# A second batch's key chain ahead of the first scores, early loads on two queues, and later weights loaded in pieces, in a two-layer gated cross-attention kernel

## The edit

- The prologue's list `FIRST` now holds the whole chain of batch 0, then the whole chain of batch 1 (second key half, splits, queries), and then the values of batch 0; turn 0 skips what the prologue has done and has a list of its own, `FIRST_TURN`.
- The transposed context of batch 0 gets a buffer of its own (in the space of a weight not yet loaded).
- Some early loads (scalars, vectors, the weights of the first projections in three parts, the tokens of batches 2 to 7) are issued from ACT; on SyncE the first context comes first, and the second context goes ahead of the mask rows.
- The projection bias, the query mask and the moments of context 2 move from the prologue into turn 0 (B, CM).
- The weights of the feed-forward parts and of layer 1 are loaded one or two at a time at the ends of turns 0 to 5 (`BULK`). The 18 pieces for 8 bits run three to a turn in turns 1 to 6 (I0, I1, I2), none in turn 0; before, six ran at the end of turn 0, and two in each of turns 1 to 6.
- Some semaphores are merged.

```diff
 ORDER = (
-    ("qh R S0 S1 K1 qm S2 V0 S3 kh V1 S4 V2 N0 T0 T1 S5 N1 km T2 T3 S6 PV0 PV1 S7 W0 T4 T5 S8 PV2 PV3 M0 W3 T6 T7 S9 PV4 PV5 M1 "
-     "S10 T8 T9 S11 PV6 PV7 M2 S12 I T10 T11 S13 PV8 PV9 S14 PV10 PV11 E S15 X0 X1 D C QX W1 W2 J A G Q K0 OUT"),
+    ("qh R S0 S1 K1 qm S2 V0 S3 kh V1 S4 V2 N0 T0 T1 S5 N1 km T2 T3 S6 PV0 PV1 S7 W0 T4 T5 S8 PV2 PV3 M0 W3 T6 T7 S9 PV4 PV5 M1 I0 "
+     "S10 T8 T9 S11 PV6 PV7 M2 I1 S12 T10 T11 S13 PV8 PV9 I2 S14 PV10 PV11 E S15 X0 X1 D C QX W1 W2 A G Q K0 OUT"),
...
-FIRST = "X0 X1 K0 K1 kh QX km Q qh qm R1 V0 V1 V2"
-SECOND = "XR X0 X1 QX Q K0"
+FIRST = ((0, "X0 X1 K0 K1 kh QX km Q qh qm R1"), (1, "X0 X1 XR K0 K1 kh QX km Q qh qm"), (0, "V0 V1 V2"))
+FIRST_TURN = "S0 S1 S2 V0 S3 V1 S4 V2 N0 S5 B S6 S7 CM S8 S9 R S10 S11 N1 S12 M0 S13 M1 S14 M2 S15 X0 X1 C QX A Q K0"
...
-INT8_FIRST = 6
+INT8_EACH = 3
+BULK = {0: ("wT1_0",), 1: ("w4_0", "wT1_1"), 2: ("w4_1",), 3: ("w4_2", "wT1_2"), 4: ("w_q1", "w_k1", "w_v1"), 5: ("w_o1",)}
...
         @block.sync
         def _(sp):
+            sp.dma_start(craw[0][0:KP, :], a["ctx_n"][0]).then_inc(craw_loaded[0], 16)
             for t, n in ((m_int, "mask0"), (m_bytes, "mask1")):
                 sp.dma_start(t, a[n]).then_inc(masks_loaded, 16)
-            sp.dma_start(craw[0][0:KP, :], a["ctx_n"][0]).then_inc(craw_loaded[0], 16)
-            for t, n in ((graw[:, :], "scal"), (vecs, "vecs")):
-                sp.dma_start(t, a[n]).then_inc(small_loaded, 16)
             sp.dma_start(x[:, 0:2, :], a["x"][:, 0:2, :]).then_inc(x_loaded, 16)
-            sp.wait_ge(one_row, 2)
-            sp.dma_start(one_scr[0], m_one).then_inc(one_stored, 16)
-            sp.dma_start(one_scr[1], m_zero).then_inc(one_stored, 16)
+            for l in range(2):
+                sp.dma_start(ob_row[:, l, :], a[f"w_o{l}"][HD:HD + 1, 0, :]).then_inc(projection_loaded, 16)
+            sp.wait_ge(ident_ready, 2)
+            sp.dma_start(one_scr[0], m_one).then_inc(mask_rows_stored, 16)
+            sp.dma_start(one_scr[1], m_zero).then_inc(mask_rows_stored, 16)
+            sp.dma_start(craw[1][0:KP, :], a["ctx_n"][1]).then_inc(craw_loaded[1], 16)
...
                 if turn + 1 < NB:
+                    if l == 0 and turn == 0:
+                        store_keys(s, 1)
                     store_queries(s, turn + 1)
-                    if l == 0 or turn:
+                    if turn:
                         store_keys(s, turn + 1)
+                    elif l == 0:
+                        place_keys(s, 1)
                     place_queries(s, turn + 1)
                     if l == 0:
+                        if turn == 1:
+                            sp.wait_ge(const_rows[0], 16 * (2 * NBUF + 3))
                         place_fill(s, turn + 1)
-                    if l == 0 or turn:
+                    if turn:
                         place_keys(s, turn + 1)
+                    elif l == 0:
+                        sp.wait_ge(prologue_done, 1)
+                        for part in range(3):
+                            sp.dma_start(ob[part:part + 1, :, :], ob_parts[:, part]).then_inc(const_rows[0], 16)
+                        constant_rows(0, 2)
...
-            sp.dma_start(w_raw[:, :, 2 * D:4 * D], a["w_attn0"][:, :, 2 * D:4 * D]).then_inc(rest_loaded, 16)
-            sp.dma_start(craw[1][0:KP, :], a["ctx_n"][1]).then_inc(craw_loaded[1], 16)
-            sp.dma_start(mqk_bytes, a["maskqk"]).then_inc(rest_loaded, 16)
-            sp.dma_start(x[:, 2:NB, :], a["x"][:, 2:NB, :]).then_inc(tokens_and_projection_loaded, 16)
             load_keep(0, 1)
-            load_keep(0, 2)
-            sp.dma_start(craw[2][0:KP, :], a["ctx_n"][2]).then_inc(craw_loaded[2], 16)
-            for l in range(2):
-                sp.dma_start(ob_row[:, l, :], a[f"w_o{l}"][HD:HD + 1, 0, :]).then_inc(tokens_and_projection_loaded, 16)
-            sp.dma_start(w_o[0][:, :, :], a["w_attn0"][:, :, 3 * D:4 * D]).then_inc(tokens_and_projection_loaded, 16)
             sp.wait_ge(const_rows[0], 64)
             place_fill(s, 0)
             store_keys(s, 0)
             store_queries(s, 0)
             place_keys(s, 0)
             place_queries(s, 0)
-            for n in range(3):
-                sp.dma_start(wT1[n][:, :], a[f"ffn0_{n}"]).then_inc(ffn_w_loaded[0], 16)
-            sp.wait_ge(prologue_done, 1)
...
-            for n in range(3):
-                sp.dma_start(w4[n][:, :], a[f"ffn1_{n}"]).then_inc(ffn_w_loaded[1], 16)
...
+            sp.dma_start(craw[2][0:KP, :], a["ctx_n"][2]).then_inc(craw_loaded[2], 16)
+            load_keep(0, 2)
+            sp.dma_start(mqk_bytes, a["maskqk"]).then_inc(masks_loaded, 16)
+            sp.wait_ge(projection_loaded, 32)
+            sp.dma_start(w_o[0][:, :, :], a["w_attn0"][:, :, 3 * D:4 * D]).then_inc(projection_loaded, 16)
             for turn in range(NB):
                 turn_transfers(0, turn)
+                for name in BULK.get(turn, ()):
+                    bulk_load(name)
...
         @block.scalar
         def _(act):
 
-            act.dma_start(w_raw[:, :, 0:2 * D], a["w_attn0"][:, :, 0:2 * D]).then_inc(w_raw_loaded, 16)
+            act.dma_start(graw[:, :], a["scal"]).then_inc(small_loaded, 16)
+            act.dma_start(vecs, a["vecs"]).then_inc(small_loaded, 16)
+            act.dma_start(w_raw[:, :, D:2 * D], a["w_attn0"][:, :, D:2 * D]).then_inc(w_raw_loaded, 16)
+            act.dma_start(w_raw[:, :, 0:D], a["w_attn0"][:, :, 0:D]).then_inc(w_raw_q_loaded, 16)
+            act.dma_start(w_raw[:, :, 2 * D:4 * D], a["w_attn0"][:, :, 2 * D:4 * D]).then_inc(rest_loaded, 16)
+            act.dma_start(x[:, 2:NB, :], a["x"][:, 2:NB, :]).then_inc(rest_loaded, 16)
...
                     first_token_norms(NORM["x_rest"], 2, NB)
-                    context_moments(2)
-                    query_mask()
                     gate_factors()
-                    projection_bias()
-                    dve.wait_ge(w0_scaled, 2 * 3)
-                    dve.tensor_copy(gm[0:1, 13:14], graw[0:1, 0:1]).then_inc(prologue_done, 1)
                     keys(0, 0, 1)
+                    keys(0, 1, 1)
...
+                        elif kind == "B":
+                            projection_bias()
+                            query_mask()
+                            dve.wait_ge(w0_scaled, 2 * 3)
+                            dve.tensor_copy(gm[0:1, 13:14], graw[0:1, 0:1]).then_inc(prologue_done, 1)
...
                     elif k == 0:
-                        pe.wait_ge(s["q32_ready"], HALF)
+                        pe.wait_ge(s["q32_ready"], 2 * HALF)
                     elif k == 1:
-                        pe.wait_ge(s["k32_ready"], (n + 1) * HALF)
+                        pe.wait_ge(s["k32_ready"], 2 * HALF if n == 0 and l == 0 else (n + 1) * HALF)
```

More of the change, by code:

```diff
@@ L113, in turn_items @@
         names = DRAIN[l]
+    elif l == 0 and turn == 0:
+        names = FIRST_TURN
     elif l == 0 and turn == NB - 1:
@@ L118, in turn_items @@
     for name in names.split():
[L119 to L123, removed]
+        kind, k, n = item(name, turn)
+        if kind == "I":
+            if turn < NB - 1:
+                yield kind, (turn - 1) * INT8_EACH + k, 0
             continue
-        kind, k, n = item(name, turn)
         if kind == "W" and not 2 <= turn < NB:
@@ L129, in turn_items @@
             continue
-        if l == 1 and n == 1 and kind in ("kh", "km", "K", "qh", "qm"):
+        if n == 1 and kind in ("kh", "km", "K", "qh", "qm"):
             continue
@@ L309, in build_program @@
         craw_loaded, w_raw_loaded = [sem(f"craw_loaded{i}") for i in range(NBUF)], sem("w_raw_loaded")
-        tokens_and_projection_loaded = sem("tokens_and_projection_loaded")
+        projection_loaded = sem("projection_loaded")
         masks_loaded, w1_loaded = sem("masks_loaded"), sem("w1_loaded")
-        ffn_w_loaded = [sem(f"ffn_w_loaded{l}") for l in range(2)]
+        wT1_loaded, w4_loaded, w_raw_q_loaded = sem("wT1_loaded"), sem("w4_loaded"), sem("w_raw_q_loaded")
         ident_ready, mask_rows_ready, mask_rows_stored = sem("ident_ready"), sem("mask_rows_ready"), sem("mask_rows_stored")
@@ L319, in build_program @@
         wT_mm, wT_ready = [sem(f"wT_mm{l}") for l in range(2)], [sem(f"wT_ready{l}") for l in range(2)]
-        one_row, one_stored, ones_beside_v = sem("one_row"), sem("one_stored"), [sem(f"ones_beside_v{l}") for l in range(2)]
+        ones_beside_v = [sem(f"ones_beside_v{l}") for l in range(2)]
         w4_scaled, w4_abs, w4_const_ready = sem("w4_scaled"), sem("w4_abs"), sem("w4_const_ready")
@@ L335, in build_program @@
                 attn[l][n] = [sem(f"{n}{i}_{l}") for i in range(NBUF)]
-        g0 = {n: sem(f"ffn0_{n}") for n in ("col_ready", "colT_mm", "max_ready", "bc_mm", "zq_ready", "zT_mm",
+        g0 = {n: sem(f"ffn0_{n}") for n in ("col_ready", "max_mm", "zq_ready", "zT_mm",
                                             "zT0_ready", "zT1_ready", "gate_mm", "up_mm", "sil_ready", "h_ready", "hq_ready",
```

(69 more changed lines are left out.)

44 lines of the change are left out of this document (17 added, 27 removed).

## What the kernel has to compute

```python
# attention of layer 0: x is normalised twice (here and ahead of it), kv is the context
xn  = layer_norm(x, g_x, b_x);   kvn = layer_norm(kv, g_kv, b_kv)
q   = (xn @ w_q)  -> 16 heads of 16;   k, v = split(kvn @ w_kv) -> 16 heads of 16
attn = softmax(where(padding_mask == 0, -1e9, q @ k.T * 16 ** -0.5))
out  = (attn @ v) @ w_proj + b_proj
x = x + tanh(g_xattn[0]) * out
# feed-forward of layer 0: weights and activations rounded to 8-bit integers, per row of the weight
# attention of layer 1: the keys masked, then a query mask with -inf; no norm of the context
# feed-forward of layer 1: weights and activations rounded to 4-bit floats, blocks of 16
```

## Where the time went without the edit

| | before |
|---|---|
| device time, median of 3 runs | 597.68 us (594.35 to 598.79) |
| profiled execution: time, span | 596.91 us, 595.1 us |
| mean granted TensorE clock, share of full speed | 0.917 |
| busy: PE, DVE, ACT, POOL | 484.1, 385.5, 251.2, 133.7 us |
| loaded and stored by DMA | 54.37 MB, mean 91 GB/s |

### Profiler output for the unedited kernel

The page is one execution under the profiler, slowest core; times in us unless marked ns, Lnnn a source line. Parts: engine busy times, 40 slices in busy tenths (PEclk is TensorE's granted clock), DMA queues, the critical chain, the costliest instruction groups (busy, mean ns, idle before and its releaser), DMA issues.

```text
span 595.1 us, 10736 instructions
## 1 busy us (share of the span) xinstructions
PE 484.1 (81%) x4003; PEld 326.0 (55%) x4003; DVE 385.5 (65%) x1196; ACT 251.2 (42%) x552; POOL 133.7 (22%) x147
## 2 busy tenths in 40 slices
PE   6557459999999978858637999999999985698984
PEld 3334236766666645633525666766666662465663
DVE  4357538888787754588976555555555546788972
ACT  3322217656756632616621535535535442222220
POOL 2212011354565443202020211211202000112120
PEclk9887659999999977968987999999999997999997
DMA  4877846556536550221034456466255000000000
GB/s 111 183 146 275 246 100 133 133 112 148 125 73 134 115 136 8 66 52 40 1 80 108 124 120 134 108 124 140 66 100 137 7 2 0 1 8 17 9 16 16
DMA packets 42343, 54.37 MB, mean 91 GB/s; under 512 B 19068, under 2 KB 35260, under 8 KB 40718
## 3 DMA queue, kind: packets, MB, share of 16 engines
q1 hardware_dynamic: 42018, 53.15, 38.3%
q10 hardware_dynamic: 272, 0.52, 0.3%
HBM read 40.53 MB, written 12.95 MB: 90 GB/s over the span
## 4 chain that ended last, share of the span: by engine, by line
PE 33%; issue 19%; DVE 17%; ACT 3%; DMA 1%; POOL 1%; SPq 0%; POOLq 0%; ACTq 0%; DVEq 0%
PE psum L1658 4%; PE psum L1404 4%; PE psum L1473 3%; PE psum L1460 3%; PE psum L1675 3%; PE psum L1442 3%; DVE arena L1025 2%; PE psum L1506 2%; PE psum L1421 2%; PE psum L1382 2%; PE psum L1332 1%; DVE arena L1021 1%; PE psum L1666 1%; DVE arena L999 1%; PE psum L1456 1%
## 5 line engine op out<-in xcount | busy, mean ns | idle before, releaser
L1442 PE MATMUL psum<-arena 99*112 99x375 bf16 (+1 forms) x256 | 87.9, 361 | 36.7 <-issue 18.5
L747 ACT ACTIVATE arena<-psum 125x448 f32<-125x448 f32 x192 | 94.0, 543 | 51.3 <-PE psum L1460 50.3
L1025 DVE CUSTOM_DVE_ANT_0 arena<-psum,maskqk 112x375 bf16<-112x375 f32 x128 | 68.4, 546 | 40.7 <-issue 39.1
L1021 DVE TENSOR_REDUCE arena<-psum 112x1 f32<-112x375 f32 x128 | 66.1, 543 | 36.6 <-PE psum L1442 34.0
L530 POOL TENSOR_TENSOR arena<-arena 128x750 f32<-128x750 f32 (+1 forms) x32 | 34.1, 1065 | 228.6 <-ACT arena L715 228.6
L1460 PEld LDWEIGHTS psum<-arena 102*125 102x125 bf16 x768 | 67.9, 142 | 14.1 <-ACT arena L747 3.8
L1460 PE MATMUL psum<-arena 102*125 102x112 bf16 x768 | 72.0, 226 | 2.0 <-ACT arena L747 2.0
L1442 PEld LDWEIGHTS psum<-arena 99*112 99x112 bf16 (+1 forms) x256 | 34.0, 136 | 65.0 <-issue 48.0
L1473 PE MATMUL psum<-arena 125*32 125x112 f32 x1536 | 58.9, 273 | 0.0
L1404 PE MATMUL psum<-arena,w_k 128*128 128x375 f32 x128 | 52.6, 539 | 1.0 <-DVE arena L988 1.0
L1421 PE MATMUL psum<-w_v,arena 128*125 128x256 f32 x192 | 52.3, 398 | 1.1 <-ACT arena L706 1.1
(11 more groups left out here) (193 smaller groups left out, 739.1 us busy)
## 6 DMA issues: line engine op xcount, KB each, us to landing
k_scr<-arena SPq DMA_DIRECT2D x48, 187.5 KB, 2.7
arena<-k_scr SPq DMA_DIRECT2D x16, 562.5 KB, 6.5
arena<-k_scr SPq DMA_DIRECT2D x16, 375.0 KB, 7.6
arena<-in_ctx_n SPq DMA_DIRECT2D x8, 375.0 KB
arena<-k_scr SPq DMA_DIRECT2D x16, 187.5 KB, 8.6
arena<-in_ctx_T SPq DMA_DIRECT2D x8, 375.0 KB, 3.4
q_scr<-arena SPq DMA_DIRECT2D x48, 56.0 KB, 2.7
arena<-q_scr SPq DMA_DIRECT2D x16, 168.0 KB, 3.0
```

Of the source, the lines that this page charges most:

```text
L747: act.activation(pr[k % NP], t_bank[k % 2][0:KP, 0:GROUP * SQ], ACT.Exp).then_inc(s["p_ready"], 1)
L1021: dve.tensor_reduce(nmax[:, k:k + 1], s_bank[at_bank][0:SQ, 0:SK], AX.X, ALU.max, negate=True).then_inc(s["nmax_ready"], 1)
L1025: dve.tensor_tensor_reduce(masked[at_bank], s_bank[at_bank][0:SQ, 0:SK], maskqk[:, :], 1.0, -2 * INF, ALU.add, ALU.max, accum_out=nmax[:, ...
L1442: pe.matmul(s_bank[at % NS][0:SQ, 0:SK], qx[i][0:rows, k, :], kx[i][0:rows, k, :], start=True, stop=True).then_inc(s["s_mm"], 1)
```

## A guess before measuring

Waits on chained transfers, not an engine, were taken to set the pace of the first 81 us. 597.7 - 20 + 3 = 581, less about 1 for a shorter cold start, gave 580 us, range 571 to 589.

## Measured

The kernel now needs 1.0% less time.

The changed kernel took 589.66 us (median of 20 runs); the kernel before took 596.69 us beside it. The ratio of the runs is 0.9898, with a 95% interval of 0.9876 to 0.992: faster by 1.0%, or about 6 us, where about 18 were forecast (580 us from 597.7). The time lies just above the range of the forecast, 571 to 589. The ratio leaves out two executions of the changed kernel at a lower clock, one of which took 687.34 us at a mean granted clock of 0.643. The profiled execution has a span of 586.8 us against 595.1.

A forecast was written before the change was run, and what follows sets the result against it.

The forecast's parts named there:

- the sign: Whole kernel: faster by over 1% with chance 0.88, within 1% 0.08, slower 0.04.
- the gap closes: Turn 0: batch 1's early keys are placed in time, so turn 1 starts near 61 us instead of 81, minus 20.
- the weights' new place: Ends of turns: weights queue ahead of the next small stores, taken as a loss of 1 us.
- first scores at 41 us: Prologue: the first scores of turn 0 start at about 41 us, 4 to 5 us earlier than before.
- high keys, put at 34 us: Prologue: batch 1's high keys come at 34 us, its lowest key parts at 38.
- three pieces a turn, taken as 2 us: Turns 1 to 6: three weight pieces instead of two, up to 0.9 us each turn, 0 to 5 us, taken as 2.
- way to the other side: First scores at 55 us, each turn pays 2 us, turn 1 starts near 78, end at 607; slower had chance 0.04.
- a shorter cold start: Start of the kernel: less about 1 us in the sum.

## Review

### Why the prediction had the sign right, and the reason and the size wrong

The forecast was 580 us, 571 to 589; the kernel took 589.66.

**The main cause.** The kernel got faster because the later weights (six of 768 KB, three of 256 and eight pieces of 32, 5.8 MB) no longer stand ahead of the second batch's key stores in SyncE's program, which issues its transfers in order. In the old kernel SyncE waited 9.3 us for constant rows that it had issued behind the first three of them (3.1 us in the kernel without these weights there), then took 8.3 us to issue the rest, and TensorE stood idle for 15.02 us ahead of turn 1. With that part put alone into the old kernel (and the pieces of 8-bit weight work on VectorE moved with it, as it needs) the time was 585.86 us, no more than the whole change's 589.66. With the weights put back ahead of turn 0 in the changed kernel the time was 604.84 us, more than the old kernel's 597. The four kernels that all have three pieces a turn, with ratios to the old kernel in brackets:

| | weights ahead of turn 0 | weights at the ends of turns |
|---|---|---|
| key chain (making, storing and placing the second batch's keys) and early loads as before | 599.5 us (1.006) | 585.86 us (0.9863) |
| key chain early, early loads on two queues | 604.84 us (1.0153) | 589.66 us (0.9898) |

Down a column, the rest of the change (the early chain, its new loads and what moved into turn 0) adds 5.3 and 3.8 us; the first pair has intervals that lie apart, in the second pair they overlap, but the traces show the second batch's scores at 66.50 us without the early chain and at 71.52 with it. Along a row, the weights' place takes off 13.6 and 15.2 us.

**Step that came out, for another reason: the gap closes.** The prediction put 15 us of idleness out of turn 0, and it went: turn 0's scores to turn 1's take 21.5 us where they took 35.5 (20 was forecast). But it credited the early key chain, and priced the weights' new place as a loss of 1 us. That was the wrong part: with the early chain, but the weights back ahead of turn 0, a gap of 12.57 us was left; with the weights moved and the chain where it was, this stretch took 22.6 us, so that the rest of the change is worth 1.1 us in it, while its first scores come 6.2 us later (50.02 against 43.87). That the sign came out right is in this respect luck. The old trace had the evidence, and the prediction did not read it: the last key part was made from 53.82 to 55.3 us, and its store issued at 64.25, with SyncE busy issuing weights from 53.42 to 61.71. The wait was of the queue's program and of what had been loaded ahead, not of the chain's arithmetic.

**Step that failed first: first scores at 41 us.** They came at 50.02, 9.0 us later than forecast and 4.4 us later than in the old kernel. The prediction moved the mask rows and the early loads without pricing them: it kept the first batch's key evictions at the old times. The changed kernel makes the mask rows 3.4 us later (stored from 10.24 instead of 6.86), and the store to load takes 6.6 us instead of 3.2, among the early loads of the second queue, so the first key eviction waits 5.02 us for its keep row (the mask that it applies to the keys) and starts at 20.30 instead of 16.75. With the mask rows made and loaded first again, the first scores came at 46.41 and the kernel took 585.76 us (ratio 0.9853, 0.9784 to 0.9923, which overlaps with that of the whole change). On this the Trainium skill, in "DMA: Bandwidth & Descriptors", section "Issuing engines are not separate DMA queues", says that transfers from several engines end up on the same 16 DMA engines and interleave, and that issuing from a second engine saves only issue time. The store to load of 6.5 us that stayed with the mask rows first, with the second queue's loads in flight, agrees; no run took these loads away to show it.

The rest of those 9 us is the second batch's chain. Its high keys, put at 34 us, were stored from 42.74; 3.7 us of this is the first batch's delay (stored from 25.37 instead of 21.72), and 5.1 lie between the two batches. TensorE waited 4.93 us there for the second context's norm, and the second batch's key matmuls took 2.87 us per half, against 1.53 in the first batch's chain before, with a granted clock of 0.62 from 25 to 35 us and 0.50 from 35 to 45. The wait of 5.03 us for the first key eviction, ahead of it, is not needed for this clock: with the mask rows first it was gone, and the clock was 0.50 and 0.54 in the same stretches and the matmuls took 2.87 us again.

**Step that was mis-sized: three pieces a turn, taken as 2 us.** They cost 8.2 us over turns 2 to 6 (116.7 us instead of 108.6). With the pieces alone moved in the old kernel the five turns also took 116.7 us, and the weights queued at the ends of turns added nothing. The prediction took a piece at up to 0.9 us, from one on the chain with 0.87; in the changed kernel they take 0.61 to 1.36. It also counted one piece more a turn, and less than half of it, where two come to stand among the maxima: the added one, and the one that had its place behind them at the turn's end. Measured are 1.64 us a turn (8.2 over five); two at 0.87 would be 1.74, which is near it, though the pieces' lengths differ. The prediction's own way to the other side, 2 us a turn, was nearer than its sum. A piece between two maxima delays those behind it, and with them the split that TensorE's transpose waits for at the end of the turn: in the old kernel with the pieces alone moved, TensorE waited 8.1 us for maxima and their split in these turns. Putting two of the three at the turn's end, in the changed kernel, was no cure: 595.33 us.

**Term that was missing: turn 7.** It takes 17.1 us instead of 23.8. The old kernel waited 2.21 us ahead of it, by its program for the last placement, and from 219 to 226 us ran at a granted clock of 0.50; with the longer turns there is no wait. With the pieces alone moved in the old kernel the wait vanished too, and turn 7 took 17.27 us. So the pieces give back most of what they take (8.2 against 6.5 in that kernel, which ends 2.4 us above the old). On the clock the Trainium skill, "TensorE: Matmul & The Clock Gate", section "HAM oscillation — how this bites in real kernels", describes a kernel whose waits for transfers, of about 3 to 5 us, leave the next stretch cold. The trace agrees only in part: the wait is 2.21 us, and the clock still stood at 1.00 from 213.9 to 216 us behind it; in the changed kernel, without the wait, it was 0.75 and 0.87 from 206.0 to 215.0. Whether the wait alone causes the low clock is not settled: with eight dummy matmuls in it the kernel took 592.36 us (ratio 0.9957, 0.9919 to 0.9995), but in the one traced execution a wait of 0.83 us was left, and the clock fell all the same.

The sum, in the traced executions: -14.0 in turn 0, +4.4 ahead of it, -0.7 in turn 1, +8.2 in turns 2 to 6, -6.7 in turn 7, +0.5 behind, together -8.3 us, where the prediction had -20 + 3 less 1 for a shorter cold start. The miss of about 10 us is 9.0 in the first scores, 1.5 in turn 0 and 6.2 in the pieces, less the 6.7 of turn 7, which no step had foreseen; without that stroke of luck the forecast would have been further off.

### What to carry to other kernels

When an engine waits for data that goes out and comes back by DMA, compare the moment at which the last part is made with the moment at which its store is issued. Where they lie apart, as here (55.3 and 64.25 us), look at what the queue's program issues and waits for in between; here moving the bulk loads was worth more than computing earlier. Price every small producer that a reordering delays (here a mask row), since a whole chain may hang on it. A piece of work put between the steps of a loop that paces another engine cost most of its length here, although VectorE was busy only 65% of the span.

### What the runs showed of the hardware that was not expected

The same three multiplications on VectorE (128x256 each) took 3.64 us in all while POOL ran its own operations on the weights, and 0.87 us 19 us later, in the kernel that had two of its pieces at the ends of the turns. The kernel before has the same effect: its three took 0.87 us while POOL was idle, and 2.56 us six us later beside POOL's work on the weights.

```profile
117.40 0.87 DVE L954 TENSOR_SCALAR wT<-wT,w_inv 128x256 f32<-128x256 f32 x3
...
123.13 2.56 DVE L954 TENSOR_SCALAR wT<-wT,w_inv 128x256 f32<-128x256 f32 x3
...
123.49 1.79 POOL L569 TENSOR_TENSOR w<-w_const,w 128x768 f32<-128x768 f32 x1
```

In the kernel with the pieces at the ends of the turns the conversion of 128x1536 took 2.59 us, against 0.95 in the kernel before. The Trainium skill, "SBUF — State Buffer", section "Who interferes with whom", says that such a `tensor_scalar` can enter a mode that takes a port pair shared with GpSimd, and that one of the two then fully blocks. The 3.64 us beside POOL's 1.79 and 1.54 us operations, and the 2.56 beside 1.79, agree; no run here took POOL's work away to show it alone.

The lower clock also lasted: in the old kernel's turn 7 it stood at 0.50 over 7.0 us in which TensorE was busy all the time.
